# A conditioned layer and an attention block in one kernel: the next group's first layer moved behind the attention of chunks 2 and 3

### Which function is being tuned?

```
w  = L0_cond_weights[itok]                       # per batch a 64 x 64 matrix
x  = x + einsum('bct,bcd->bdt', x, w)            # first layer: mixes the 64 tokens of a batch
q, k, v = x @ Wq.T, x @ Wk.T, x @ Wv.T           # 16 heads of 32
q  = q * min(cond_1, 4)                          # per batch
attn = softmax(causal(q @ k.T / sqrt(32)))       # 64 x 64 per batch and head
x  = x + (attn @ v) @ Wo.T
```

### Which lines change?

On TensorE, `first_layer(g + 1)` moves from behind q3 to directly behind `attend(g - 1, 1)`, and `scores(sec, 0)` from behind q2 to behind k2. VectorE and ScalarE follow that order. On SyncE the loads of x and weights are issued a group earlier: the first section issues those for groups 1 and 2, and section g those for group g + 2, behind the probability moves of chunks 2 and 3 of group g-1. SyncE's loop over groups is unrolled.

```diff
@@ -166,8 +166,6 @@
         turned = sem("turned")
         probT_moved = sem("probT_moved")
         attending = sem("attending")
-        layering = sem("layering")
-        loading = sem("loading")
         storing = sem("storing")
         moving = sem("moving")
         av_full = sem("av_full")
@@ -229,17 +227,24 @@
             sp.dma_start(raw["wv"], w_chunks["wv"]).then_inc(raw_loaded["wv"], 16)
             sp.dma_start(raw["wo"], w_chunks["wo"]).then_inc(raw_loaded["wo"], 16)
+            def load_layer(g):
+
+                sp.wait_ge(layer_full, 2 * g)
+                load_x(g)
+                load_w(g, range(GB), [w_loaded] * GB)
+
             def section(sec, gen):
                 g = sec.g
-                if not sec.last:
-                    sp.wait_ge(layer_full, 2 * g + 2).then_inc(loading, 1)
-                    load_x(g + 1)
-                    load_w(g + 1, range(2), [w_loaded] * GB)
-                if not sec.first:
+                if sec.first:
+                    load_layer(1)
+                    move_x1T(1)
+                    load_layer(2)
+                else:
                     move_prob(g - 1, 1)
-                if not sec.last:
-                    load_w(g + 1, range(2, GB), [w_loaded] * GB)
-                    move_x1T(g + 1)
+                    if g + 2 < G:
+                        load_layer(g + 2)
+                    if not sec.last:
+                        move_x1T(g + 1)
                 move_prob(g, 0)
                 if sec.last:
                     store(sec, g - 1, (gen - 1) % GENS, 0)
@@ -252,9 +257,8 @@
             sp.wait_ge(probT_zero, 1)
             section(section_first, 0)
-            with sp.Fori(1, G - GENS, GENS) as g:
-                for i in range(GENS):
-                    section(steady(g + i), (1 + i) % GENS)
+            for g in range(1, G - 1):
+                section(steady(g), g % GENS)
             section(section_last, (G - 1) % GENS)
             for p in range(PAIRS):
                 store(epilogue, G - 1, (G - 1) % GENS, p)
@@ -394,16 +398,13 @@
                 k_copy(sec, 1)
                 attn_hi(g - 1, 2)
                 attn_hi(g - 1, 3)
+                if not sec.last:
+                    for p in range(PAIRS):
+                        x1_copy(g + 1, (gen + 1) % GENS, p)
                 k_copy(sec, 2)
                 exp(g, 0)
-                if not sec.last:
-                    x1_copy(g + 1, (gen + 1) % GENS, 0)
-                    x1_copy(g + 1, (gen + 1) % GENS, 1)
+                k_copy(sec, 3)
                 exp(g, 1)
-                if not sec.last:
-                    x1_copy(g + 1, (gen + 1) % GENS, 2)
-                    x1_copy(g + 1, (gen + 1) % GENS, 3)
-                k_copy(sec, 3)
                 for p in range(PAIRS - 1):
                     v_copy(sec, p)
                 exp(g, 2)
@@ -560,25 +561,25 @@
                 q_scale(sec, 0)
                 attn_lo(g - 1, 0)
                 attn_lo(g - 1, 1)
+                if not sec.last:
+                    add_eye(g + 1)
                 q_scale(sec, 1)
                 attn_lo(g - 1, 2)
                 attn_lo(g - 1, 3)
+                if not sec.last:
+                    turn_x1(g + 1, (gen + 1) % GENS, 0)
+                    turn_x1(g + 1, (gen + 1) % GENS, 1)
                 q_scale(sec, 2)
+                if not sec.last:
+                    turn_x1(g + 1, (gen + 1) % GENS, 2)
+                    turn_x1(g + 1, (gen + 1) % GENS, 3)
                 mask_scores(g, 0)
                 max_rows(g, 0)
                 mask_scores(g, 1)
+                q_scale(sec, 3)
                 max_rows(g, 1)
-                if not sec.last:
-                    add_eye(g + 1)
-                q_scale(sec, 3)
                 sum_rows(g, 0)
-                if not sec.last:
-                    turn_x1(g + 1, (gen + 1) % GENS, 0)
-                    turn_x1(g + 1, (gen + 1) % GENS, 1)
                 sum_rows(g, 1)
-                if not sec.last:
-                    turn_x1(g + 1, (gen + 1) % GENS, 2)
-                    turn_x1(g + 1, (gen + 1) % GENS, 3)
                 turn_prob(g, 0)
                 mask_scores(g, 2)
                 max_rows(g, 2)
@@ -656,7 +657,7 @@
                 pe.wait_ge(w_ready, g + 1)
                 if not (isinstance(g, int) and g == 0):
                     pe.wait_ge(x_loaded, g * 64)
-                    pe.wait_ge(masked, g * C - 2).then_inc(layering, 1)
+                    pe.wait_ge(masked, 2 if g == 1 else (g - 1) * C)
                 for a in range(2):
                     if isinstance(g, int) and g == 0:
                         pe.wait_ge(x0_loaded[a], 32)
@@ -728,13 +729,14 @@
                     f = f"{kind}{2 * n + 1}"
                     pe.wait_ge(emptied[sec.bank(f)], sec.filled(f))
                 if n == 0:
-                    if not sec.first:
+                    if sec.last:
                         pe.wait_ge(masked, g * C)
-                    pe.wait_ge(x1_copied, g * PAIRS + PAIRS)
-                elif sec.last:
+                    else:
+                        pe.wait_ge(x1_copied, g * PAIRS + (PAIRS if sec.first else 2 * PAIRS))
+                elif sec.first:
+                    pe.wait_ge(x1_copied, 2 * PAIRS)
+                else:
                     pe.wait_ge(masked, g * C + 2)
-                else:
-                    pe.wait_ge(x1_copied, g * PAIRS + 2 * PAIRS)
                 for c in (2 * n, 2 * n + 1):
                     for b in range(GB):
                         p, b2 = b // 2, b % 2
@@ -802,12 +804,12 @@
                 project_T(sec, "q", 1)
                 project_T(sec, "k", 1)
                 attend(g - 1, 1)
-                project_T(sec, "q", 2)
-                scores(sec, 0)
-                project_T(sec, "k", 2)
-                project_T(sec, "q", 3)
                 if not sec.last:
                     first_layer(g + 1)
+                project_T(sec, "q", 2)
+                project_T(sec, "k", 2)
+                scores(sec, 0)
+                project_T(sec, "q", 3)
                 project_T(sec, "k", 3)
                 project_v(sec, 0)
                 scores(sec, 1)
```

### What did one profiled run look like?

The page is one execution under the profiler, slowest core; times in us unless marked ns, Lnnn a source line. Parts: engine busy times, 40 slices in busy tenths (PEclk is TensorE's granted clock), DMA queues, the critical chain, the costliest instruction groups (busy, mean ns, idle before and its releaser), DMA issues.

```text
span 463.9 us, 13610 instructions
## 1 busy us (share of the span) xinstructions
PE 443.4 (96%) x5860; PEld 350.5 (76%) x5860; DVE 281.2 (61%) x345; ACT 130.5 (28%) x209; POOL 128.8 (28%) x77
## 2 busy tenths in 40 slices
PE   6699988999999999999999999999999999999997
PEld 6377666878887788878787688887887788888875
DVE  2342878388744877288752876457762877457742
ACT  3412534132411541123411423124401423112400
POOL 3000453044400641034400543015600543015600
PEclk9899998999999999999999999999999999999999
DMA  7750035202442043502453034601444024300232
GB/s 187 251 132 0 16 80 140 55 4 68 116 143 54 13 112 110 142 7 47 111 150 70 3 83 124 162 12 31 108 142 97 4 65 131 81 4 1 69 116 90
DMA packets 39289, 38.63 MB, mean 83 GB/s; under 512 B 8962, under 2 KB 25410, under 8 KB 39234
## 3 DMA queue, kind: packets, MB, share of 16 engines
q1 hardware_dynamic: 36706, 36.16, 29.4%
q10 hardware_dynamic: 2400, 1.57, 1.4%
q0 software_dynamic: 128, 0.07, 0.1%
HBM read 13.66 MB, written 8.39 MB: 48 GB/s over the span
## 4 chain that ended last, share of the span: by engine, by line
PE 79%; SPq 7%; DVE 6%; DMA 3%; issue 3%; ACT 1%; DVEq 0%
PE work L685 49%; PE work L717 18%; PE score L742 5%; PE av L757 4%; PE score L665 3%; SPq L205 2%; SPq L187 1%; DMA w_sb<-in_L_cond_weights_dram 1%; DVE prob L485 1%; DMA probT<-probT 1%; SPq L195 1%; SPq L194 1%; DVE rowmax L492 1%; DVE QT L477 1%; DVE rowsum L496 1%
## 5 line engine op out<-in xcount | busy, mean ns | idle before, releaser
L288 POOL TENSOR_TENSOR prob<-prob,rowmax 128x1024 f32<-128x1024 f32 x32 | 61.6, 1926 | 267.4 <-DVE rowmax L492 267.4
L293 POOL TENSOR_TENSOR prob<-prob,rowinv 128x1024 f32<-128x1024 f32 x32 | 62.8, 1965 | 38.6 <-DVE rowinv L498 38.6
L317 ACT ACTIVATE KT<-work 128x512 f32<-128x512 f32 x32 | 19.1, 598 | 128.0 <-PE work L685 128.0
L685 PE MATMUL work<-x1T_h,wqT_l 128*128 128x512 f32 x128 | 52.7, 412 | 1.1 <-DVE QT L477 1.0
L685 PE MATMUL work<-wvT_h,x1T_l 128*128 128x512 f32 x128 | 51.0, 398 | 2.0 <-DVE woT_l L436 1.4
L685 PE MATMUL work<-x1T_h,wkT_l 128*128 128x512 f32 x128 | 51.7, 404 | 1.1 <-DVE QT L477 0.4
L485 DVE TENSOR_TENSOR prob<-score,mask 128x1024 f32<-128x1024 f32 x32 | 39.0, 1219 | 21.3 <-PE score L742 21.3
L685 PE MATMUL work<-x1T_l,wqT_h 128*128 128x512 f32 x128 | 50.7, 396 | 0.0
L685 PE MATMUL work<-x1T_h,wqT_h 128*128 128x512 f32 x128 | 50.3, 393 | 0.0
L685 PE MATMUL work<-x1T_h,wkT_h 128*128 128x512 f32 x128 | 50.0, 390 | 0.0
L685 PE MATMUL work<-x1T_l,wkT_h 128*128 128x512 f32 x128 | 49.9, 390 | 0.0
(11 more groups left out here) (69 smaller groups left out, 656.6 us busy)
## 6 DMA issues: line engine op xcount, KB each, us to landing
probT<-probT SPq DMA_DIRECT2D x64, 128.0 KB, 2.3
out_dram<-x SPq DMA_DIRECT2D x32, 256.0 KB, 2.0
x_sb<-in_x_dram SPq DMA_DIRECT2D x30, 256.0 KB, 4.3
x1T<-turned_x SPq DMA_DIRECT2D x112, 64.0 KB
prob<-in_L_cond_Wq_dram ACTq DMA_DIRECT2D x4, 256.0 KB, 4.7
prob<-in_L_cond_Wk_dram SPq DMA_DIRECT2D x1, 1024.0 KB, 5.3
x<-in_L_cond_Wv_dram SPq DMA_DIRECT2D x1, 1024.0 KB, 8.4
x<-in_L_cond_Wo_dram SPq DMA_DIRECT2D x1, 1024.0 KB, 11.5
```

The lines of the kernel that those rows point to most:

```text
L288: nc.gpsimd.tensor_tensor(prob[:, c], prob[:, c], broadcast(rowmax, c), ALU.subtract).then_inc(shifted, 1)
L293: nc.gpsimd.tensor_tensor(prob[:, c], prob[:, c], broadcast(rowinv, c), ALU.mult).then_inc(normed, 1)
L317: return nc.scalar.activation(o, i, ACT.Copy)
L685: last = nc.tensor.matmul(bank, left[a](c), right[b](c), start=(n == 0), stop=(n == 3 * C - 1))
```

### How long did it take before?

| what | value |
|---|---|
| time, median of 3 runs | 463.84 us (462.29 to 464.79) |
| profiled execution: time, span | 465.66 us, 463.9 us |
| mean granted TensorE clock | 0.993 of full speed |
| PE (TensorE) busy | 443.4 us, 96% |
| DVE, ACT, POOL busy | 281.2, 130.5, 128.8 us |
| TensorE's named waits from 92 to 448 us | 2.0 us in all, longest 0.9 us |

### What was expected?

Between 92 and 448 us the prediction took the kernel to be bound by the sum of TensorE's matmuls, none removed. Its terms: 463.84 + 11.2 + 0.5 - 1.0 - 2.0 = 472.5 us, range 469.0 to 475.5.

### Did it help?

The kernel now needs 1.2% more time.

The changed kernel takes 469.06 us, median of 6 runs (467.72 to 471.95); the kernel before, timed beside it, 463.45 us (462.29 to 464.79). The ratio is 1.0122, 95% interval 1.0086 to 1.0159: slower by 5.6 us.

A forecast was written before the change was run, and what follows sets the result against it.

The forecast's parts named there:

- the clock: First section, after TensorE's 13 us idle: clock hardly better than 0.54 of its speed, perhaps 0.5 us worse.
- the price: First section, SyncE's queue: group 2 loads delay the probT moves, all of it landing on TensorE, 11.2 us in the sum.
- the savings: Fewer switches of matmul kind in the six steady sections and fewer TensorE waits: 3.0 us together.
- the change of matmul kind: Six steady sections: one switch saved each, about 0.1 us in and as much out; 1.0 us in the sum.
- the short waits of the kernel before: TensorE's waits between 92 and 448 us, 2.0 us in all: most may go; 2.0 us in the sum.
- The other side of the forecast: First section: loads issued while SyncE is idle, probT moves keep their start, 460.8 us; faster by over 0.5% had 0.05.

### Why was the prediction right, and where its sizes were off?

The prediction said 472.5 us, slower, with a loss of 11.2 us once in the first section, 0.5 us for the clock, and savings of 3.0 us. The measured median is 469.06 us: the direction and the mechanism hold. The range, 469.0 to 475.5, holds the time by 0.06 us only, and that is luck: the forecast was a loss of 8.7 us, the measured loss is 5.6 us, and three terms were mis-sized, all towards slower.

**The main cause is a place in a queue.** The loads of x and weights for group 2, moved into the first section, stand between the 16 moves of the transposed x1 (the x1T moves) and the moves of the probabilities on SyncE's queue. Their 12 issues fill it for 12.6 us (65.85 to 78.40), and the first attention block waits 12.16 us instead of 2.03. Counted from the start of the x1T moves, the moves of the probabilities begin 10.0 us later than before, and they land 2.4 us after their issue, as before (2.3): the loss is the place in the queue. Two runs show it from both sides. With those two calls exchanged, and everything else of the change kept, the kernel took 462.07 us beside 464.94 for the kernel before, a ratio of 0.9919 (0.9889 to 0.9949). With the loads alone moved there, and the old order kept on all other engines, it took 472.89 us, a ratio of 1.0158 (1.0118 to 1.0199), and waited 12.00 us at the same place.

**It is mostly time in the queue, not bytes.** With the four x loads (1 MB) kept ahead of the moves and only the eight weight loads (0.13 MB, 9.2 us of issue) put behind them, the first attention waited 5.61 us instead of 12.16, so 6.5 of the 10 us went with a ninth of the bytes. In that run the moves landed 4.7 to 5.0 us after their issue, where in the changed kernel they took 2.4: directly behind x the bytes do count. The Trainium skill ("DMA: Bandwidth & Descriptors", Issuing engines are not separate DMA queues) says that DMAs from all issuing engines run on the same 16 DMA engines and interleave; the slower landing fits that, though here SyncE had issued all of them. The same section calls the sequencer's time to initiate a DMA usually small beside the DMA; here it was what counted, 9.13 us for eight loads of 16 KB. Of the 1.1 us of each of these loads 0.47 us is the DMA instruction, and 0.50 us are the instructions that bring the batch's index into a register and work with it (0.27 us the load of the index alone).

**First step off: the price, 11.2 us forecast, 10.1 measured.** From the start of the x1T moves to the first attention took 29.77 us instead of 19.63. Two things made the forecast too high. It took the length of the loads, 13.3 us, from an earlier set in the start-up; here the same twelve issues took 12.6. And it put in more than its own rows give: the x1T moves ended at 67.65 us, the old probability moves began at 70.42, when VectorE had finished transposing (70.39), so a load of 13.3 us delays them by 67.65 + 13.3 - 70.42 = 10.5 us, and the sum has 11.2. Some 0.3 us of small differences go the other way, such as x1T moves of 12.63 us instead of 12.49.

**Second step off: the clock, 0.5 us worse forecast, 0.6 us better measured.** From the first to the second attention took 13.73 us after the change and 14.33 before. TensorE comes out of the long wait at a granted clock of 0.50 and is at full clock before 87.4 us. Before the change the slow stretch (0.54, 76.4 to 79.3) came later and fell mostly on dense products: six of them started 0.42 to 0.60 us apart, where 0.23 is usual, and after the change only three were slowed like that. The attention block, on which the first part of the slow stretch fell after the change, took 2.04 us instead of 1.48 at full clock. Counted from start to start, the block lost 0.6 us and the products 0.6 after the change, 0.2 and 1.5 before. A longer idle did not cost more: after waits of 12.16, 12.00, 5.61 and 2.03 us the stretch to the second attention took 13.73, 13.96 (the loads alone moved), 14.27 (x loads ahead, weight loads behind) and 14.33 us (before), each from one profile. The Trainium skill ("TensorE: Matmul & The Clock Gate", Part 1: The HAM clock gate) puts it so: "the default state is throttled, and activity releases the throttle"; the trace agrees, with 0.50 behind the idle and 1.00 once the matmuls had run.

**Third step off: the savings, 3.0 us forecast, 4.2 in the profile.** The six steady sections took 314.89 us instead of 318.35, and the last section with the end 0.7 us less. The forecast had 1.0 us for the change of matmul kind that each section saves and 2.0 us for the short waits of the kernel before. The first came out: the three steady sections of the kernel before in which TensorE has no named wait take 52.58 to 52.74 us, those of the changed kernel 52.48 on average, about 0.2 us a section and 1.1 us over six. The other three sections of the kernel before, in which the waits lie, are together 2.4 us longer than those without; in the changed kernel only a wait of 0.4 us is left behind 90 us. The last 0.7 us were in no term of the forecast. So the waits were put a little too low, and the end at nothing. The longest of the waits, in the timeline of the kernel before:

```profile
226.77 2.19 ACT L317 ACTIVATE x1T_h<-x1T 128x512 fp32r<-128x512 f32 x4 [1.11 <-DMA x1T<-turned_x]
...
227.27 1.90 POOL L293 TENSOR_TENSOR prob<-prob,rowinv 128x1024 f32<-128x1024 f32 x1 [0.81 <-DVE rowinv L498]
...
227.43 2.29 DVE L469 TENSOR_TENSOR x1T_l<-x1T,x1T_h 128x512 fp32r<-128x512 f32 x1 [0.24 <-ACT x1T_h L317]
...
229.65 0.68 DVE L520 TENSOR_TENSOR x<-work,x 128x512 f32<-128x512 f32 x1
...
230.38 0.50 PE L717 MATMUL work<-woT_h,attnT_l 128*128 128x512 f32 x1 [0.87 <-DVE x L520]
```

The x1T moves land late, VectorE's first subtraction starts just as GpSimd normalises, takes 2.29 us instead of 0.63 (its shortest in the same trace), and the residual that frees a PSUM bank comes 0.87 us too late for TensorE. In the section before, GpSimd meets the second subtraction instead (two took 2.40 us from 175.59), and the residual at 174.99 has already begun. The Trainium skill ("SBUF — State Buffer", Who interferes with whom) says that a DVE instruction with two SBUF inputs contends with a GpSimd instruction that reads SBUF; the trace agrees with it, no run tested it. What was late were the x1T moves: this set took 12.78 us, the set of the section before 10.91. In the changed kernel the moves begin earlier, 14.6 us after an attention block ends (165.23 - 150.59), in this section of the kernel before 16.2 us (212.57 - 196.36). That is room enough for such a set. With the two calls exchanged, in the new order, a set took just as long, and TensorE had no named wait from 92 to 430 us; first the kernel before, then that run:

```profile
212.57 12.78 SPq L205 DMA_DIRECT2D x1T<-turned_x  x16
```

```profile
213.14 12.78 SPq L203 DMA_DIRECT2D x1T<-turned_x  x16
```

How much of the savings is lasting is only partly settled. The kernel before with the moved loads alone has the old order too, and its six steady sections took 316.20 us: the new order is better than that by 1.3 us, of which 0.55 us is one wait at an attention block. The other 2.1 us of the profile of before are mostly waits that this run did not have. It differs from the kernel before also in SyncE's unrolled loop and the earlier loads, so whether the waits went with these or only vary from one execution to the next is not shown: there is one profile of each. The 0.7 us at the end is a hole inside the last attention block (0.89 us before, 1.22 us in the run with the loads alone moved, none in the three runs with the new order); the profile names no cause for it. In time, the change with the two calls exchanged is worth 2.9 us by the medians (0.6%), 0.8% by the ratio (0.9919).

**The other side of the forecast** was 460.8 us, should the loads be issued while SyncE has nothing else to do. The exchange of the two calls came near to it, 462.07 us, which is 2.9 us below the kernel before, where the forecast had 3.0; it still pays a wait of 1.26 us at the second attention, because the loads then push the second set of moves back.

### What carries over to other kernels?

When loads are moved a stage earlier, write out the issuing engine's queue in program order with the time of each issue, and look at what stands directly behind them: twelve loads held the queue for 12.6 us, though eight of them bring only 16 KB each, and the four moves behind them fed the next matmuls. Put whatever a waiting engine needs first, and the prefetch behind it, if it has slack; here that cut the loss of 10 us to a wait of 1.3 us one block later. A change whose steady part gains 0.2 us a stage can still lose by one badly placed call in the first stage, so the prologue of a pipeline is to be costed by itself.

### What was not expected of the hardware?

Four moves that land in 2.3 to 2.4 us otherwise took 4.7 to 5.0 us when issued directly behind 1 MB of loads on the same queue. And a longer idle of TensorE cost no more in clock: after 12.16 us of it the stretch from the first to the second attention took 13.73 us, after 2.03 us 14.33. What the slow stretch fell on made the difference: after the long idle it took 0.6 us from the attention block and 0.6 from the dense products, after the short one 0.2 and 1.5.
